# Clipping `up` with two rectifiers on ScalarE in the second batch's layer-0 experts

**Profiler page.** How to read it: one execution, slowest core, us unless ns; L and a number is a source line. 1 busy time by engine, 2 the same in 40 slices (tenths; PEclk the granted TensorE clock), 3 DMA queues, 4 the chain that set the end, 5 groups by cost and what they waited for, 6 DMA issues and landing times. The chain is left out here.

```text
span 396.0 us, 6552 instructions
## 1 busy us (share of the span) xinstructions
PE 329.1 (83%) x2467; PEld 225.1 (57%) x2467; DVE 268.3 (68%) x746; ACT 190.2 (48%) x346; POOL 22.2 (6%) x45
## 2 busy tenths in 40 slices
PE   5879869868799999958688699996864689998896
PEld 5746533647556546756344365656532556965795
DVE  3757851485966546685789987767489786645764
ACT  2448826358786435455433256887223247426000
POOL 8000000000000000002900000000200000000000
PEclk9999979889899999975969899998895688999999
DMA  8730000000033303000211120100000000000101
GB/s 246 160 76 2 2 0 2 0 2 2 1 112 108 106 2 106 0 2 2 107 53 53 55 91 17 55 0 2 0 0 0 2 2 0 2 2 26 28 1 55
DMA packets 15734, 14.66 MB, mean 37 GB/s; under 512 B 4756, under 2 KB 13400, under 8 KB 15704
## 3 DMA queue, kind: packets, MB, share of 16 engines
q1 hardware_dynamic: 14840, 13.20, 11.0%
q10 hardware_dynamic: 864, 1.05, 0.9%
HBM read 13.13 MB, written 1.11 MB: 36 GB/s over the span
## 5 line engine op out<-in xcount | busy, mean ns | idle before, releaser
L601 PE MATMUL psum<-hT,gup 128*128 128x512 f32 x128 | 64.3, 627 | 0.0
L611 PEld LDWEIGHTS psum<-downg,act_sb 128*128 128x128 f32 x256 | 34.4, 199 | 21.5 <-issue 11.7
L990 ACT ACTIVATE t_sb<-psum,gub 128x512 f32<-128x512 f32 x32 | 22.0, 687 | 39.1 <-PE psum L601 25.3
L611 PE MATMUL psum<-downg,act_sb 128*128 128x128 f32 x256 | 35.7, 285 | 6.0 <-DVE act_sb L1412 6.0
L601 PEld LDWEIGHTS psum<-hT,gup 128*128 128x128 f32 x128 | 23.3, 203 | 21.7 <-issue 19.8
L818 PE MATMUL psum<-ewg,hm 128*128 128x128 f32 x256 | 32.9, 281 | 2.5 <-DVE hm L1591 2.5
L818 PEld LDWEIGHTS psum<-ewg,hm 128*128 128x128 f32 x256 | 30.6, 191 | 7.6 <-DVE hm L1591 4.2
L917 ACT ACTIVATE featT<-psum 128x512 f32<-128x512 f32 (+1 forms) x48 | 23.7, 524 | 14.5 <-PE psum L419 14.0
L1591 DVE SCALAR_TENSOR_TENSOR hm<-psum,hT 128x512 f32<-128x512 f32 x32 | 21.8, 688 | 12.9 <-PE psum L818 11.3
L1399 DVE SCALAR_TENSOR_TENSOR t_sb<-t_sb,wb 128x512 f32<-128x512 f32 x32 | 21.9, 684 | 10.7 <-ACT t_sb L990 6.5
L419 PE MATMUL psum<-ident,feat 128*128 128x128 f32 x160 | 27.3, 310 | 1.7 <-ACT featT L917 1.7
(11 more groups left out here) (210 smaller groups left out, 592.9 us busy)
## 6 DMA issues: line engine op xcount, KB each, us to landing
wb<-w_rows SPq DMA_DIRECT2D x16, 512.0 KB, 3.7
x_sb<-in_L_attn_x_dram SPq DMA_DIRECT2D x4, 256.0 KB, 5.8
gup<-_L_ffn_gate_up_proj_dram SPq DMA_DIRECT2D x1, 1024.0 KB, 6.5
out_dram<-x_sb SPq DMA_DIRECT2D x4, 256.0 KB, 2.3
featT<-in_L_wmod_dram ACTq DMA_DIRECT2D x2, 384.0 KB, 3.6
downg<-in_L_ffn_down_proj_dram SPq DMA_DIRECT2D x1, 512.0 KB
ewg<-in_L_ffn_expert_W_dram SPq DMA_DIRECT2D x1, 512.0 KB
wqkv<-in_L_attn_w_kv_dram ACTq DMA_DIRECT2D x1, 128.0 KB, 5.2
```

The source lines that it names most:

```text
L601: filled(mm(ps, gup[:, e, c:c + I], hT[:, bcols(b, k)], start=True, stop=True), key)
L611: last = mm(sums[k][:, t * P:(t + 1) * P], act_sb[:, i % 2, t * P:(t + 1) * P], downg[:, b, e, :], start=False, stop=(e == E - 1), skip_gr ...
L990: freed(fn(t_sb[:, i % 2, :], ready(act, key), ACT.Gelu_apprx_sigmoid, bias=gub[:, 0, e:e + 1]), key)
```

**Old kernel.**

| what | value |
|---|---|
| time, median of 3 runs | 397.59 us (395.98 to 398.92) |
| profiled execution | 398.09 us, its span 396.0 us |
| TensorE matmuls busy | 329.1 us (83%) |
| VectorE busy | 268.3 us (68%) |
| ScalarE busy | 190.2 us (48%) |
| GpSimd busy | 22.2 us (6%) |
| mean granted TensorE clock | 0.909 |

**Task.**

```python
gu = jnp.einsum('th,ehf->tef', flat, gate_up_proj) + gate_up_bias
gate = jnp.minimum(gu[..., :I], LIMIT)            # LIMIT = 7
up = jnp.clip(gu[..., I:], -LIMIT, LIMIT)
glu = gate * jax.nn.sigmoid(gate * ALPHA)
act = (up + 1.0) * glu
down = jnp.einsum('tei,eih->teh', act, down_proj) + down_bias
out = jnp.einsum('teh,te->th', down, w)
```

**Change tried.** For batch 1 alone, stage D's up goes through two `Relu` activations on ScalarE. The first reads PSUM and gives relu(7 - up); the second reads and writes `u_sb` and gives relu(14 - that), which is clip(up) + 7. VectorE's clip is dropped and its product adds the constant that is left, so that it is (u - 6) * t. Two small constant tiles are added. A new semaphore `moe_u` tells VectorE that u is there, and between the two activations ScalarE waits for its own first one (`moved`). Batch 0 keeps its code. The tables `TIMES` and `BEHIND`, which order all stages of both batches on all engines, have new values throughout.

```diff
-TIMES = {("A", 0): (9.87, 20.56, 31.26, 41.95, 52.65), ("B", 0): (50.02, 56.7, 63.38),
-         ("C", 0): (71.73, 79.46, 87.84), ("D", 0): (86.52, 100.91, 115.29, 128.51, 142.9),
-         ("A", 1): (52.74, 66.79, 80.84, 94.89, 108.94), ("B", 1): (121.53, 128.19, 139.88),
-         ("C", 1): (151.59, 155.8, 160.0), ("D", 1): (148.6, 166.19, 182.94, 199.82, 217.41),
-         ("E", 0): (148.74, 158.72, 163.37), ("F", 0): (169.5, 188.48),
-         ("G", 0): (199.88, 204.4, 217.32, 229.54, 243.17), ("H", 0): (220.9, 242.32, 263.74),
-         ("I", 0): (186.5, 202.1, 225.55), ("E", 1): (148.21, 150.19, 150.63),
-         ("F", 1): (217.28, 249.26), ("G", 1): (167.2, 176.48, 185.75, 195.03, 202.75),
-         ("H", 1): (207.24, 216.13, 231.83), ("I", 1): (206.81, 210.32, 213.83)}
+TIMES = {("A", 0): (0.33, 19.0, 30.85, 49.8, 51.45), ("B", 0): (46.64, 53.32, 60.34),
+         ("C", 0): (72.76, 82.11, 90.64), ("D", 0): (83.43, 97.87, 112.07, 125.04, 139.47),
+         ("A", 1): (55.47, 65.4, 82.37, 96.42, 110.47), ("B", 1): (123.03, 129.8, 140.99),
+         ("C", 1): (154.02, 156.66, 161.04), ("D", 1): (152.36, 169.75, 188.08, 203.69, 221.79),
+         ("E", 0): (136.61, 145.97, 152.69), ("F", 0): (171.31, 192.65),
+         ("G", 0): (201.26, 205.9, 218.57, 230.95, 244.69), ("H", 0): (226.15, 246.97, 268.32),
+         ("I", 0): (171.26, 185.81, 209.32), ("E", 1): (147.6, 149.58, 149.8),
+         ("F", 1): (213.09, 246.35), ("G", 1): (179.04, 187.24, 196.51, 204.74, 212.46),
+         ("H", 1): (232.35, 241.24, 258.72), ("I", 1): (160.03, 171.36, 173.0)}
...
                 def shifted(i, k, e):
                     key = ("up", b, k, e)
-                    freed(fn(u_sb[:, i % 2, :], ready(act, key), ACT.Identity, bias=gub1[:, e:e + 1]), key)
+                    u = u_sb[:, i % 2, :]
+                    if b == 0:
+                        freed(fn(u, ready(act, key), ACT.Identity, bias=gub1[:, e:e + 1]), key)
+                        return
+                    freed(fn(u, ready(act, key), ACT.Relu, bias=gub7[:, e:e + 1], scale=-1.0), key)
+                    moved(act, key)
+                    fn(u, u, ACT.Relu, bias=span[:, 0:1], scale=-1.0).then_inc(moe_u, 1)
...
+                const(gp.memset(span[:, :], 2.0 * LIMIT))
...
+                        v.tensor_scalar(gub7[:, :], gub[:, 1, :], -1.0, LIMIT, ALU.mult, ALU.add)
...
-                    moved(dve, ("up", b, k, e))
-                    m = mark(v.tensor_scalar(u, u, LIMIT + 1.0, 1.0 - LIMIT, ALU.min, ALU.max))
+                    if b == 0:
+                        moved(dve, ("up", b, k, e))
+                        m = mark(v.tensor_scalar(u, u, LIMIT + 1.0, 1.0 - LIMIT, ALU.min, ALU.max))
...
                     dve.wait_ge(moe_tw, n + 1)
-                    dve.wait_ge(dve_step, m)
-                    v.tensor_tensor(act_sb[:, i % 2, :], u, t, ALU.mult).then_inc(moe_act, 1)
+                    if b == 0:
+                        dve.wait_ge(dve_step, m)
+                        v.tensor_tensor(act_sb[:, i % 2, :], u, t, ALU.mult).then_inc(moe_act, 1)
+                        return
+                    dve.wait_ge(moe_u, i + 1)
+                    v.scalar_tensor_tensor(out=act_sb[:, i % 2, :], in0=u, scalar=1.0 - LIMIT, in1=t,
+                                           op0=ALU.add, op1=ALU.mult).then_inc(moe_act, 1)
```

More of the change, by code:

```diff
@@ L61 @@
 NQ = P // Q
-TIMES = {("A", 0): (9.87, 20.56, 31.26, 41.95, 52.65), ("B", 0): (50.02, 56.7, 63.38),
[8 rows of a table removed]
-BEHIND = {("ACT", "A", 0): -0.2, ("DVE", "A", 0): 2.11, ("ACT", "B", 0): -0.78, ("DVE", "B", 0): 0.0, ("ACT", "C", 0): 0.0,
[6 rows of a table removed]
+TIMES = {("A", 0): (0.33, 19.0, 30.85, 49.8, 51.45), ("B", 0): (46.64, 53.32, 60.34),
[8 rows of a table added]
+BEHIND = {("ACT", "A", 0): -2.87, ("DVE", "A", 0): -5.89, ("ACT", "B", 0): -0.54, ("DVE", "B", 0): -2.4, ("ACT", "C", 0): 0.0,
[6 rows of a table added]
           ("DVE", "I", 1): 0.0}
@@ L206, in adaln_two_layers @@
         gub1 = sb("gub1", [P, E])
+        gub7 = sb("gub7", [P, E])
+        span = sb("span", [P, 1])
         downg = sb("downg", [P, B, E, D])
@@ L329, in adaln_two_layers @@
         moe_tw = sem("moe_tw")
+        moe_u = sem("moe_u")
         moe_act = sem("moe_act")
@@ L404, in adaln_two_layers @@
         steps_d = [(k, e) for k in range(NBLK) for e in range(E)]
-        N_CONST = 3 + 1 + NQ + 4 + 2 + 3 + 3 + 3 * NF + 4
+        N_CONST = 1 + 3 + 1 + NQ + 4 + 2 + 3 + 3 + 3 * NF + 4
         FOLD = [B, 3 * B - 1]
```

**Forecast.** No engine bounds the kernel throughout: VectorE paces the second batch's early expert steps, ScalarE the later ones. 397.6 - 1.5 (code) - 1.5 (order) = 394.6 us; predicted 394.5 us, range 386 to 403.

**Effect.** Run time went down by 0.76%.

The kernel after takes 393.15 us (median of 20 runs, 390.07 to 395.53); the kernel before takes 395.86 us beside it (median of 20, 392.95 to 398.92). The ratio is 0.9924, with a 95% interval of 0.9895 to 0.9953: about 3 us faster.

What follows compares the result with a forecast made beforehand.

Steps and rivals of the forecast that it cites:

- VectorE's pace: Second batch's layer-0 experts beside first batch's selection: about 7 of 16 steps lose a 0.41 us clip, 2.9 us off.
- ScalarE's cost: About 4 of the 16 expert steps, where ScalarE is full: added passes cost 2.7 us, half charged, 1.4 us.
- the credit that failed: At 300 to 330 us, new order tables shorten TensorE's wait for the second batch's selection: 1.5 us off, an estimate.
- The code: Second batch's 16 expert steps: 2.9 us saved on VectorE less 1.4 us charged on ScalarE, net -1.5 us.
- The feared way to the other side: Second batch's experts where ScalarE runs exponentials: 10.9 us of rectifiers in series with TensorE, half lost, about 403 us.
- The chances: Whole kernel: faster by over 1% 0.42, within 1% 0.34, slower by over 1% 0.24.

**Why the total was right and its parts were not.**

**The main cause.** The kernel is faster because VectorE holds up the second batch's first 8 expert steps, and the clip was part of VectorE's work there. In the first of them the clip stood in front of `qn`, the reduction that opens the first batch's top-34 selection (1.33 us); in the others VectorE sets the pace, with pieces of that selection between the steps in four of the seven (2.18 us). Rectifiers in those 8 steps alone, with the old order, gave a ratio of 0.9898 (0.9863 to 0.9933) to the kernel before, the whole gain; rectifiers in the last 8 alone gave 1.0005 (0.9964 to 1.0047). The medians of all 12 runs of each were 392.77 and 398.17 us, against 396.58. The whole change gave 0.9924 (0.9895 to 0.9953).

**VectorE's pace, right in kind; one clip missed.** The prediction took 2.9 us off the path, 7 steps of 0.41 us. With the old order and the rectifiers in the first 8 steps, the stretch from `qn` to the first residual, which closes these 8 steps, fell by 2.18 us (34.85 to 32.67). So the pace itself gave less than was forecast. There the period of a step beside the selection fell from 5.38 to 5.00 us. Another 1.33 us came off ahead of `qn`, in the stretch from the first batch's last product (28.55 to 27.22). Together 3.5 us. The 1.33 us come from the clip of the second batch's first step, which took 2.56 us and not 0.41. The prediction let these experts begin at about 205 us and took the clip's price from 205 to 275 us, where 14 of the 16 clips lie; this one began at 193.57. The timeline of before, VectorE and GpSimd:

```profile
193.18 2.67 POOL L1161 TENSOR_TENSOR ewg<-ewg,gate 128x1024 f32<-128x1024 f32 x1
193.57 2.56 DVE L1402 TENSOR_SCALAR u_sb<-u_sb 128x512 f32<-128x512 f32 x1
195.81 1.44 POOL L1161 TENSOR_TENSOR ebg<-ebg,gate 128x512 f32<-128x512 f32 x1
196.26 1.53 DVE L1412 TENSOR_TENSOR act_sb<-u_sb,t_sb 128x512 f32<-128x512 f32 x1
197.72 1.21 DVE L1436 TENSOR_REDUCE qn<-qv 128x128 f32<-128x1024 f32 x1
```

The same place in the kernel after:

```profile
189.66 2.75 POOL L1171 TENSOR_TENSOR ewg<-ewg,gate 128x1024 f32<-128x1024 f32 x1
190.30 2.66 DVE L1428 SCALAR_TENSOR_TENSOR act_sb<-u_sb,t_sb 128x512 f32<-128x512 f32 x1
192.38 1.71 POOL L1171 TENSOR_TENSOR ebg<-ebg,gate 128x512 f32<-128x512 f32 x1
192.89 1.21 DVE L1453 TENSOR_REDUCE qn<-qv 128x128 f32<-128x1024 f32 x1
```

A GpSimd operation over SBUF was under way, and the clip ended with it, at 196.13 us against 195.85; then the product met the next one and took 1.53 us and not 0.69. Without the clip the product alone waits for the first one, and `qn` starts at once behind it. With the new order and the old code two waits stood there again, on the weighting of gate (2.75 us) and the clip (1.48 us), and that stretch took 28.48 us, so what shortened it was the clip's removal and not the order. TensorE, which waits for `qn`, idled 4.3 us there before and 2.1 us after (2.9 us with the old order and the rectifiers in the first 8 steps). The Trainium skill ("SBUF — State Buffer", section "SBUF: two separate sides") says that GpSimd and certain VectorE operations take a shared pair of ports as an exclusive lock, and the loser waits for the whole instruction; these rows agree with it.

**ScalarE's cost, right in place, somewhat too large.** The prediction charged 1.4 us where ScalarE is full. With the rectifiers in the last 8 steps alone, the second half of the experts took 40.35 us against 39.48 before, both at a granted clock of 0.96; that is 0.87 us, net of the clip that went. In the new order, 38.87 us with rectifiers stood against 38.11 with no clip at all, both at 1.00; 0.76 us. In the first half the pass costs nothing that shows: with the old order 32.67 us with the rectifiers against 32.74 us with the clip simply left out. The two passes take 0.685 and 0.722 us each, as long as was assumed (0.684). The Trainium skill ("ScalarE: Activation LUTs", section "Rules for kernel authors") would keep `relu`, `max` and `min` on VectorE. By the time of one instruction the trace agrees (0.41 us there, two ScalarE passes of 0.69 and 0.72 here, one of them in place of a bias that was needed anyway). By the time of the kernel it does not hold in the first 8 steps, where VectorE is the full engine and the move gave the whole gain. The Trainium skill ("Perfetto Trace Analysis", section "Optimizing Scalar/DVE Operations") says that offloading some work from VectorE to ScalarE may make sense where VectorE is saturated; the first 8 steps agree with that (0.9898), and in the last 8, where ScalarE is full, nothing was gained (1.0005).

**The new order: the credit that failed.** The prediction credited the order tables with 1.5 us, for an order that would shorten the stretch in which TensorE waits for the second batch's selection, "with no row for its size". That stretch, from the second residual of the experts to the cast that closes the selection, did not get shorter: 39.14 us before and 39.37 after, at the same granted clock of 0.81, and 37.56 us with the rectifiers in all steps and the old order, at 0.86. The times show no gain either. The new tables with the old code gave 1.0033 (0.9961 to 1.0105), on three of seven runs; six of the seven took 399.0 to 402.0 us, above all 23 of before beside them, so alone the order may well cost time. With no clip the two orders gave 0.9888 (new) and 0.9889 (old). With the rectifiers the new order gave 0.9924 and the old one 0.9902, but the medians of all runs gave 0.9932 and 0.9953, so there the sign is not settled. The order does move work. The selection of the first batch now holds 5 products and no longer 4, from its first `MAX8` to its cast (24.43 us, 24.08 before), and the first half ends 0.9 us sooner than with the old order (31.80 and 32.67 us); the later stretches do not keep that.

**The sum.** The code was put at -1.5 us. By the ratio it measured -3.9 us (0.9902 of 395.5 us; -5.3 to -2.5 by the interval), by the median of all 12 runs -1.9 us. In the traces the three stretches from the first batch's last product to the second residual came to 100.14 us with the rectifiers and the old order against 102.88 before, -2.7 us. The order was put at -1.5 us, and no pair of kernels shows that by the ratios. By them the two errors cancelled, and the total of -3.1 us met the measured -3.0 us by luck. The feared way to the other side, rectifiers in series with TensorE's wait for ScalarE, was the 0.8 to 0.9 us above. The chances also did not fit the sum: 394.6 of 397.6 us is a gain of 0.8%, yet a gain of over 1% was called likeliest.

**What stays open.** In single traces the time after the second residual differs by more than the effect: the last stretch, from the second selection's cast to the end, took 84.8 us before and 86.1 after, and between 85.6 and 89.5 us in the other six kernels, with the same 645 matmuls, at granted clocks of 0.92 to 0.86. Whether the change gives back part of its 3.5 to 4.7 us there, or chance did, the traces can't tell. Open, too, is what the new order does to the old code, which three of seven runs can't settle, and whether it helps the rectifiers at all.

**What to carry to other kernels.**

Moving work from a fast engine to a slower one paid here where the fast one had no gap between instructions and the slow one was idle, and it cost time where the slow one was full: split such a move by stage and keep it where the timeline shows the first case. Price an instruction by its own duration at the place where it is removed, and not by its group's mean, and check that the window of the group holds all of its instances: one clip out of 16 was worth over a third of the 3.5 us gained ahead of the last 8 steps. When a change comes with a retuned order, cross the two, as a right total says nothing of its parts, and run each combination often enough that its sign is clear.

**What the runs showed of the hardware that was not expected.**

- A 0.41 us VectorE operation took 2.56 us, and a 0.69 us one 2.66 us, when a GpSimd operation of 2.67 or 2.75 us on SBUF had started just before. In the kernel before, two such waits (2.56 and 1.53 us) followed each other on the way to `qn`.
- The first 165 us or so of the program vary by up to 3.9 us, whatever the code (first batch's last product at 165.5 to 169.4 us). In the first 30 us the granted clock was 1.00 in the profiled executions whose first batch had its last product at 168.9 to 169.4 us, 0.89 in the one at 168.4 us, and 0.83 in those at 165.5, 166.0 and 166.2 us. The fuller clock at the start went with the later product: from 50 to 75 us it was the other way about, 0.85 in before and 1.00 in after.
- Two stretches with the same matmuls and the same mean granted clock repeated to 0.01 us between kernels: 28.55 us at 0.76 and 34.85 us at 0.86, in before and with the rectifiers in the last 8 steps alone.
